# Two accumulated sums on ScalarE in place of VectorE's statistics in the last phase of a GNN and mixture-of-experts kernel

**Profiler page.** The page is one execution under the profiler, slowest core; times in us unless marked ns, Lnnn a source line. Parts: engine busy times, 40 slices in busy tenths (PEclk is TensorE's granted clock), DMA queues, the critical chain, the costliest instruction groups (busy, mean ns, idle before and its releaser), DMA issues.

```text
span 2178.5 us, 43921 instructions
## 1 busy us (share of the span) xinstructions
PE 2035.9 (93%) x15309; PEld 1139.4 (52%) x15315; DVE 1722.8 (79%) x4122; ACT 995.7 (46%) x1699; POOL 1264.7 (58%) x1396
## 2 busy tenths in 40 slices
PE   6999899997999999997999999996399999999997
PEld 3444444443444444443444444442177777777775
DVE  7678986555888888885888888885589999999984
ACT  4454333332333333332333333333576676666641
POOL 2784116674666666653444444444578888888854
PEclk9999999998999999998999999998599999999998
DMA  6764339973555555553666666664678888888853
GB/s 205 165 166 133 122 136 138 120 118 114 174 174 174 174 174 174 174 169 132 217 217 217 217 217 218 217 218 163 165 154 173 172 178 180 175 172 174 179 85 43
DMA packets 246208, 364.11 MB, mean 167 GB/s; under 512 B 115577, under 2 KB 115751, under 8 KB 245991
## 3 DMA queue, kind: packets, MB, share of 16 engines
q1 hardware_dynamic: 185175, 195.88, 35.4%
q0 software_dynamic: 60816, 165.43, 28.9%
HBM read 175.81 MB, written 165.31 MB: 157 GB/s over the span
## 4 chain that ended last, share of the span: by engine, by line
PE 74%; DVE 7%; POOL 7%; issue 5%; ACT 3%; DMA 3%; SPq 0%; DVEq 0%; POOLq 0%; ACTq 0%
PE psS L494 29%; PE psY L494 23%; PE psY L1736 10%; PE psT L1660 4%; POOL slot_table L655 3%; PE psA L1704 2%; PE psA L1705 2%; POOL node_info L655 2%; PE psS L1760 1%; DMA slot_table<-area 1%; DVE R L1370 1%; DVE area L1414 1%; PE psY L1738 1%; PE psA L1770 1%; POOL scl L676 1%
## 5 line engine op out<-in xcount | busy, mean ns | idle before, releaser
L494 PE MATMUL psY<-w_n,HT 128*128 128x512 f16 x2844 | 662.8, 383 | 22.0 <-ACT HT L877 19.9
L494 PE MATMUL psS<-w_s,HT 128*128 128x512 f16 x2844 | 652.5, 379 | 0.0
L494 PEld LDWEIGHTS psY<-w_n,HT 128*128 128x128 f16 x2844 | 279.0, 99 | 368.8 <-ACT HT L877 27.6
L494 PEld LDWEIGHTS psS<-w_s,HT 128*128 128x128 f16 x2844 | 268.5, 98 | 280.3
L904 ACT ACTIVATE RR<-R 128x512 f32<-128x512 f32 x237 | 149.5, 631 | 362.4 <-DVE R L1370 362.4
L763 POOL DMA_INDIRECT y_rows<-YB,poutT x158 | 160.9, 1018 | 188.7 <-DVE YB L1252 160.5
L756 POOL TENSOR_TENSOR scl<-ssm,halfpow 128x1 f32<-128x1 f32 x158 | 88.8, 562 | 247.0 <-DVE ssm L1388 247.0
L1262 DVE SCALAR_TENSOR_TENSOR SB<-psS,downs,bias 128x512 f32<-128x512 f32 x237 | 177.7, 750 | 55.8 <-PE psS L494 51.7
L494 PE MATMUL psS<-w_w,raw 128*128 128x512 f16 x948 | 217.4, 379 | 0.0
L1252 DVE SCALAR_TENSOR_TENSOR YB<-psY,YB 128x512 f16<-128x512 f32 x237 | 162.4, 685 | 29.4 <-ACT YB L871 29.2
L912 ACT ACTIVATE HH<-RR,scl 128x512 f16<-128x512 f32 x158 | 114.0, 722 | 149.0 <-POOL scl L756 149.0
(11 more groups left out here) (280 smaller groups left out, 3612.6 us busy)
## 6 DMA issues: line engine op xcount, KB each, us to landing
self_rows<-SB SPq DMA_DIRECT2D x236, 256.0 KB, 2.0
Sl<-self_rows SPq DMA_DIRECT2D x158, 256.0 KB, 4.0
area<-in_x_dram SPq DMA_DIRECT2D x78, 256.0 KB
y_rows<-YB SPq DMA_DIRECT2D x78, 256.0 KB, 5.1
out_dram<-obb SPq DMA_DIRECT2D x78, 256.0 KB, 4.2
raw<-in_L_gnn_W_neigh_dram SPq DMA_DIRECT2D x12, 256.0 KB
raw<-in_L_gnn_W_self_dram SPq DMA_DIRECT2D x12, 256.0 KB, 4.2
y_rows<-YB,poutT POOLq DMA_INDIRECT x158, 3.1
```

The source lines that it names most:

```text
L494: mm = eng.matmul(acc, lhs[:, a, c, :], w[:, bpart, c, :], start=(n == 0), stop=(stop and n == 3 * KC - 1))
```

**Timings so far.**

| | us |
|---|---|
| time, median of 3 runs (2165.85 to 2169.86) | 2169.52 |
| profiled execution: its own time | 2180.63 |
| its span | 2178.5 |
| last phase, from about 1560 us on | about 618 |
| VectorE's statistics of psO, one tile: bn_stats, bn_aggr | 0.69, 0.18 |
| TensorE: start of the aggregate at the two ends of four steps | 1812.89, 1843.08 |
| TensorE: R comes late by, in one step of four | about 0.7 |

**Computes.**

```python
def layer_norm(x, g, b):
    m = x.mean(-1, keepdims=True)
    v = ((x - m) ** 2).mean(-1, keepdims=True)
    return (x - m) / jnp.sqrt(v + EPS) * g + b

# GNN: x is (10000, 512), 10000 edges (src, dst), 3 layers
for l in range(3):
    h_neigh = segment_sum(h[src], dst, n) / deg
    rst = relu(h @ W_self[l] + h_neigh @ W_neigh[l] + b[l])
    h = rst / maximum(sqrt(sum(rst * rst, -1)), 1e-12)
x = x + h
# FFN with 8 experts of 64 hidden columns, the top 2 of which are mixed
xn = layer_norm(layernorm(x), ln_g, ln_b)
h = gelu(einsum('bsd,edh->bseh', xn, W1) + b1)
o = einsum('bseh,ehd->bsed', h, W2) + b2
combined = the two chosen experts' o, weighted by their confidence
x = x + layer_norm(layernorm(x) + combined, out_g, out_b)
```

**Modification.** VectorE no longer takes statistics of the down product. In the step of the product ACT copies the tile into a buffer that nobody reads and accumulates the row sums (`z_sum`, the last of its stages). POOL multiplies them by -1/512 (`z_mean`). One step later ACT squares tile plus negative mean and accumulates again (`z_deviations`, between `carry_rest_in` and `weights_in`); POOL's `zr_of` takes 1/512 of that sum; `z_gain` adds the negative mean. `z_gain`, `zr_of`, `result` and `put_out` are one step later than before.

```diff
--- before.py
+++ after.py
@@ -221,8 +221,9 @@
         self.fhi = sem("f3_fhi")
         self.flo = sem("f3_flo")
         self.down = sem("f3_down")
-        self.bnz = sem("f3_bnz")
-        self.aggz = sem("f3_aggz")
+        self.zsum = sem("f3_zsum")
+        self.zmean = sem("f3_zmean")
+        self.zdev = sem("f3_zdev")
         self.zv = sem("f3_zv")
         self.zr = sem("f3_zr")
         self.o1 = sem("f3_o1")
@@ -478,8 +479,10 @@
         WTT = [lt(P // 2, F16) for i in range(4)]
         zr = sb("zr", [P, 2])
         zv = sb("zv", [P, 2])
-        zm = sb("zm", [P, 2, 2])
-        st6b = sb("st6b", [P, 6])
+        sumz = sb("sumz", [P, 2])
+        zneg = sb("zneg", [P, 2])
+        ssz = sb("ssz", [P, 2])
+        z_junk = [bmat.rearrange("p c n -> p (c n)"), SB[0][:, :]]
         psWT = psT[1].rearrange("p a c n -> p (a c n)")
         psG = psA[1]
         psH = psY[0]
@@ -793,13 +796,21 @@
                 pool.wait_ge(f3.ssf, o.t + 1)
                 pool.tensor_tensor(scl[:, i:i + 1], ssm[:, i:i + 1], halfpow[:, 1:2], ALU.pow).then_inc(s.sc, 1)
 
+            def z_mean(t):
+                t = t.own
+                i = t.slot(2)
+                pool.wait_ge(f3.zsum, (t + 1).n)
+                after(pool, f3.zdev, (t + -1).n)
+                after(pool, f3.o1, (t + -1).n)
+                pool.tensor_scalar(zneg[:, i:i + 1], sumz[:, i:i + 1], -1.0 / D, None, ALU.mult).then_inc(f3.zmean, 1)
+
             def zr_of(t):
                 t = t.own
                 i = t.slot(2)
-                pool.wait_ge(f3.aggz, (t + 1).n)
+                pool.wait_ge(f3.zdev, (t + 1).n)
                 after(pool, f3.o, (t + -1).n)
-                pool.tensor_scalar(zv[:, i:i + 1], zm[:, i, 1:2], ezb[:, t.group % 4, t.place:t.place + 1], None, ALU.add
-                                   ).then_inc(f3.zv, 1)
+                pool.tensor_scalar(zv[:, i:i + 1], ssz[:, i:i + 1], 1.0 / D, ezb[:, t.group % 4, t.place:t.place + 1],
+                                   ALU.mult, ALU.add).then_inc(f3.zv, 1)
                 pool.wait_ge(f3.zv, (t + 1).n)
                 pool.tensor_tensor(zr[:, i:i + 1], zv[:, i:i + 1], halfpow[:, 1:2], ALU.pow).then_inc(f3.zr, 1)
 
@@ -814,8 +825,8 @@
                                         OUT[i], None, bounds_check=node_limit, oob_is_err=False, compute_op=ALU.add
                                         ).then_inc(f3.out[i], 16)
 
-            run_tiles(T, [(7, gather), (5, by_node), (4, norm3), (3, pow_of_group), (-9, zr_of),
-                          (-10, put_out)], 2)
+            run_tiles(T, [(7, gather), (5, by_node), (4, norm3), (3, pow_of_group), (-10, zr_of),
+                          (-9, z_mean), (-11, put_out)], 2)
             for i in range(2):
                 pool.wait_ge(f3.out[i], 16 * ((T + 1 - i) // 2))
 
@@ -978,6 +989,22 @@
                 c = C["w1"]
                 act.activation(GEL[i], psH[:, :], ACT.Gelu_apprx_tanh, scale=downs[:, c:c + 1]).then_inc(f3.gel, 1)
 
+            def z_sum(t):
+                t = t.own
+                i = t.slot(2)
+                act.wait_ge(f3.down, (t + 1).n)
+                after(act, f3.zmean, (t + -1).n)
+                act.activation(z_junk[0], psO[i][:, :], ACT.Copy, accum_out=sumz[:, i:i + 1]).then_inc(f3.zsum, 1)
+
+            def z_deviations(t):
+
+                t = t.own
+                i = t.slot(2)
+                act.wait_ge(f3.zmean, (t + 1).n)
+                after(act, f3.zv, (t + -1).n)
+                act.activation(z_junk[1], psO[i][:, :], ACT.Square, bias=zneg[:, i:i + 1], accum_out=ssz[:, i:i + 1]
+                               ).then_inc(f3.zdev, 1)
+
             def fhi(t):
                 t = t.own
                 i = t.slot(2)
@@ -986,8 +1013,8 @@
                 act.activation(FH[i][:, 0, :], HS[i], ACT.Copy).then_inc(f3.fhi, 1)
 
             run_tiles(T, [(4, lambda t: carry_hi(t, 3)), (-8, fhi), (4, lambda t: relu(t, 3)),
-                          (4, sum_squares3), (4, carry_rest_in), (-7, weights_in), (-1, xn), (-1, xhi),
-                          (-3, gate_tanh), (-7, gelu)], 2)
+                          (4, sum_squares3), (4, carry_rest_in), (-10, z_deviations), (-7, weights_in), (-1, xn),
+                          (-1, xhi), (-3, gate_tanh), (-7, gelu), (-9, z_sum)], 2)
 
 
         @block.vector
@@ -1536,23 +1563,12 @@
                 dve.wait_ge(f3.fhi, (t + 1).n)
                 dve.tensor_tensor(FH[i][:, 1, :], HS[i], FH[i][:, 0, :], ALU.subtract).then_inc(f3.flo, 1)
 
-            def z_stats(t):
-                t = t.own
-                dve.wait_ge(f3.down, (t + 1).n)
-                dve.bn_stats(st6b[:, :], psO[t.slot(2)][:, :]).then_inc(f3.bnz, 1)
-
-            def z_mean_var(t):
-                t = t.own
-                dve.wait_ge(f3.bnz, (t + 1).n)
-                after(dve, f3.zv, (t + -1).n)
-                dve.bn_aggr(zm[:, t.slot(2), :], st6b[:, :]).then_inc(f3.aggz, 1)
-
             def z_gain(t):
 
                 t = t.own
                 i = t.slot(2)
-                dve.wait_ge(f3.aggz, (t + 1).n)
-                dve.scalar_tensor_tensor(Z[i], psO[i][:, :], zm[:, i, 0:1], ogb[:, :], ALU.subtract, ALU.mult
+                dve.wait_ge(f3.zdev, (t + 1).n)
+                dve.scalar_tensor_tensor(Z[i], psO[i][:, :], zneg[:, i:i + 1], ogb[:, :], ALU.add, ALU.mult
                                          ).then_inc(f3.o1, 1)
 
             def result(t):
@@ -1568,7 +1584,7 @@
             run_tiles(T, [(-8, hs), (3, x2), (2, group_scales), (-4, confidences), (3, x2_stats),
                           (4, lambda t: combine(t, 3)), (-3, logits), (-8, flo), (-3, largest), (3, x2_mean_var),
                           (-3, largest_index), (6, lambda t: one_hot(t, 3)), (-3, gaps), (3, group_vars),
-                          (-9, z_stats), (-3, hots), (-9, z_mean_var), (-10, result), (-9, z_gain), (-1, xlo)], 2)
+                          (-3, hots), (-11, result), (-10, z_gain), (-1, xlo)], 2)
 
 
         @block.tensor
```

**Outcome.** Change in run time: +1.4%.

| | before | after |
|---|---|---|
| median | 2168.43 us (2165.85 to 2169.86, 4 runs) | 2199.67 us (2198.13 to 2201.34, 4 runs) |
| ratio | | 1.0145, 95% interval 1.0132 to 1.0158 |
| span of the profiled execution | 2178.5 us | 2196.4 us |
| relu start to relu start, four steps | 8.47 + 6.95 + 7.67 + 7.11 = 30.2 us | 8.79 + 7.50 + 8.10 + 7.71 = 32.1 us |
| last 67 laps of the relu | 506.7 us | 536.7 us |

A lap is the time from one relu's start to the next on ACT. Its stations are: R, VectorE's sum for a tile, which the relu reads; carry and carry product, small steps of ACT and TensorE that hand a row to the next tile; xhi and xlo, the high and low 16-bit parts of the normalised tile, made by ACT and VectorE; the gelu on ACT, of TensorE's product psY; hs, VectorE's weighting of the gelu's output; x2, VectorE's sum of the residual and the relu's output, which is scaled by POOL's `scl`.

A forecast was written before the change was run, and what follows sets the result against it. TensorE sets the pace, with a ring through ACT's and VectorE's queues close behind; the Square makes the ring the limit, 0.41 us more a step. Some 68 steps give +28 us, the end +1 us: 2198 us, between 2182 and 2214.

The forecast's parts named there:

- The ring: Last phase: R, then relu, carry and gelu on ACT, hs and x2 on VectorE, next R; 29.2 us for four steps.
- The forecast's strongest other case: ACT's waits for R, 1.41 to 2.50 us, take up the new work; TensorE keeps the pace: 2158 us; faster 0.08.
- The ring's size: A Square ahead of the gelu delays ACT's next row by about 0.65 us, so four steps need 31.8 us.
- the free lap: Relu start to next relu start, with no wait at gelu or hs, read as full speed: 6.95 us.
- POOL, the step that failed: POOL's new operation for the mean has a step of slack, so no time was added for it.
- VectorE's saving: 0.69 + 0.18 us of statistics leave VectorE behind R, before xlo, which waits for ACT's xhi; no gain counted.

**Why the forecast of 2198 us met the time, and which of its steps did not hold.**

**The outcome.** Moving the statistics of the down product from VectorE to ACT and POOL made the kernel 31 us slower (2168.43 to 2199.67 us, ratio 1.0145). Four steps of the last phase went from 30.2 to 32.1 us. Over 67 steps that would be 32 us; 30.0 us were measured between the same tiles, and the longer end adds 2.8 us in the profiled executions. Two limits make it. The larger is a ring through the queues of ACT and VectorE, which the Square of the deviations lengthened to 31.4 us. On top of it comes POOL's in-order queue, which got the mean's operation: it never waits for another engine, and VectorE waits for it three times in four steps, 0.6 of the 0.7 us that are left. With the mean made by ACT's scale and not by POOL the ratio fell to 1.0107; with the Square also moved ahead of the relu it fell to 1.0006, and the laps were those of the kernel before.

**The ring, right in mechanism.** The forecast said that R (VectorE's sum for a tile), the relu, the carry and the gelu on ACT, hs (the gelu's output weighted) and x2 (the residual sum) on VectorE and the next R follow one another through two queues with little slack under TensorE, so that ACT's waits for R are no room for work that stands before the gelu. A Square put in there, alone, without any other part of the change, cost 0.8% (ratio 1.0081) and 1.1 us in four steps. The same Square behind the gelu cost nothing (0.9989). The forecast's strongest other case, that ACT's waits of 1.4 to 2.5 us would take the new work up, is thus true behind the gelu and false ahead of it.

**The ring's size, 0.4 us too large.** The forecast had 31.8 us for four steps from the ring; the runs showed 31.3 with a Square of a constant in SBUF and 31.4 with the real one. The term that was mis-sized is the free lap. It was read as 6.95 us, from a step in which the gelu showed no wait. But there the gelu started 0.65 us after xhi (ACT's operation just before it), and in the changed kernel, where ACT is late, 0.54 us after it (1819.31 to 1819.85). In the kernel before (timelines, PE and ACT):

```profile
1820.34 0.22 PE L1738 MATMUL psY<-c2row,b1s 128*128 128x128 f16 x1
```

```profile
1819.95 0.63 ACT L955 ACTIVATE HH<-area 128x512 f16<-128x512 f32 x1
1820.60 0.69 ACT L979 ACTIVATE area<-psY,downs 128x512 f32<-128x512 f32 x1
```

The last matmul of the gelu's product ended at 1820.56. So this step was not free either: the gelu waited 0.11 us for TensorE, too little to be marked. 6.95 less 0.11 is 6.84 us; with 0.62 for the Square that gives 7.46 us, and 7.47 was measured; about four such corrections are the 0.4 us.

**POOL, the step that failed.** The forecast put POOL's operation for the mean at nothing, since it had a step of slack. That looked at latency, from the sum to the Square of the next step. What counts is how much the queue holds. POOL was 85.5% busy in the stretch, which looks like room, but the gaps before its DMA issues (0.30 + 0.30 + 0.18 us a step, and about 0.1 us between most others) had the same size in every kernel, and with them it was all but full: it waited for ACT in one step of four, for 0.45 us. The change without the Square cost 0.85% (ratio 1.0085): x2 stood behind POOL's `scl` in two steps of four, for 0.40 and 0.59 us, as much as four steps were longer (1.0 us). In the full change the same waits, and one for POOL's power of 128x8, come to 0.6 us in four steps. With the operation taken out of POOL's queue they were gone, and four steps took 31.4 us in place of 32.1. Having no wait left is not the sign by itself: with a Square behind the gelu, and with the mean made by ACT and the Square first, POOL had none either, and the laps were those of before. The sum and the mean alone, with VectorE's statistics kept and no Square, cost 0.8% (1.0078); there the gelu waited longer for TensorE and x2 never for POOL, and how the added operations bring that about stays open.

**POOL's new load is more than the new operation.** Mean lengths in the steady steps, before and after: the mean itself none and 0.36 us, `zv` 0.39 and 0.66, `ssm` 0.26 and 0.36, and the store 1.91 and 1.69. The sum of the rows went from 6.45 to 6.92 us a step. The store has the same work in both kernels, yet took 1.67 to 2.15 us before and 1.68 to 1.69 us after: a DMA row of POOL can be longer than its work, and why was not tested. `zv` is not more work (it is 0.26 us at its shortest); it is longer where it meets one of VectorE's passes with both inputs in SBUF.

**Why the total still fitted.** The forecast had 31.8 us by a ring that allows 31.4, and the kernel took 32.1 by POOL. One error of -0.4 and one omission of +0.7 nearly cancelled; the total is no evidence for the step on POOL.

**VectorE's saving, right.** The forecast gave nothing for the 0.87 us of statistics taken off VectorE, since they stood behind R and ahead of xlo (the tile's low part), which waits for ACT's xhi (the high part). With the mean made by ACT and the Square ahead of the relu, both limits undone, the ratio was 1.0006: no gain, and VectorE waited 20.1 us of 200 for xhi.

**What to carry to other kernels.**

Whether work moved to an engine with idle time is free depends on where it stands in that engine's queue: a pass over 128x512 cost 0.8% of this kernel ahead of the gelu and nothing behind it, with ACT equally loaded. Follow the lap from an instruction back to itself through every in-order queue and compare it with the pace of the busiest engine, and don't take the busy share for a queue's room: POOL at 85% busy was all but full, since the gaps before its DMA issues stayed the same in every kernel. Look at its waits for others, and then at who waits for it: a queue without waits set the pace only where others stood waiting for its results. A wait too short to be marked still counts; compare the same pair of rows from start to start in two kernels. An accumulated sum can carry its factor in the activation's scale, which saves the small operation that would scale it.

**What the runs showed of the hardware.**

In the changed kernel POOL's scalings of 128x1 (`ssm`, `zv`, `zneg`) took 0.23 to 0.28 us, or else lasted until about 0.1 us after the end of one of VectorE's passes with two SBUF inputs (timeline, DVE, x2 with RR and X, beside POOL):

```profile
1812.65 0.75 DVE L1441 SCALAR_TENSOR_TENSOR area<-RR,scl,X 128x512 f32<-128x512 f32 x1
```

```profile
1812.73 0.80 POOL L812 TENSOR_SCALAR zv<-ssz,w_n 128x1 f32<-128x1 f32 x1
```

x2 ends at 1813.40, `zv` at 1813.53. At 1829.79, with no such pass running, `zv` took 0.26 us. Likewise `ssm` took 0.60 us from 1803.65 on, beside xlo, which ran from 1803.47 to 1804.16.

The Trainium skill, in "SBUF — State Buffer", section "Who interferes with whom", states the rule: "A DVE instruction with two SBUF inputs contends with a GpSimd instruction that reads SBUF". The trace agrees, with 0.80 against 0.26 us for the same operation. No run here took the meeting away by itself, so what it costs of the 31 us was not measured; in the kernel with the mean made by ACT and the Square first, where `zv` no longer met x2, it took 0.25 to 0.27 us in every step.
